# Node program of VectorE one tile deeper, node weights loaded during the edge stage, route constants set in the first stage

## The chip, the cores and the metric

The kernel runs on one core of a Trainium2 chip. The metric is the device time of the program in microseconds, the median of the runs shown; lower is better. Engines are called by the names of the profile: PE (TensorE), DVE (VectorE), ACT (ScalarE), POOL (GpSimd), SP (SyncE, which only issues DMAs). A name with a q (SPq, ACTq) is the engine's own instruction queue, in which DMA issues are recorded.

## What is computed

One graph layer on 6250 nodes with 256 features and 206,250 sorted edges (100,000 random ones, each in both directions, and a loop for each node). Cut to what matters:

```python
xn = _layernorm(x)
# two messages per edge, summed over edges at each node
m1 = segment_sum(relu((xn @ W1_1 + b1_1)[rows] + (xn @ W2_1 + b2_1)[cols]), rows)
m2 = segment_sum(relu((xn @ W1_2 + b1_2)[cols] + (xn @ W2_2 + b2_2)[rows]), cols)
gnn = relu((xn @ Wr + br) + (concat(m1, m2) @ Wo + bo))
# linear attention: layer-normed k and v per head, one 64x64 matrix per head
mix = (q @ (k.T @ v / S)) @ wo.T + bo
x = x + gnn + mix
# mixture of 8 experts, each token to the best one, at most 977 tokens per expert
x = x + ffn(_layernorm(x))       # gate logits, softmax, argmax, relu(x w1 + b1) w2 + b2
```

## The kernel before

The program is written engine by engine: each stage is a block in which every engine has its own instruction stream, and semaphores order them. There is no scheduler; the order is the one written. Blocks follow one another with a barrier between them. The stages, with the time at which each begins in the profiled execution:

- `project` (0 us): loads indices and x, builds index tables, layer-norms x, and computes the gather table by 50 tiles of 125 nodes. VectorE begins with a row of memsets; then it waits for the indices.
- `edges` (184 us): 404 steps, four to a window and two windows to a loop pass. GpSimd issues four indirect gathers per step (line 746), VectorE adds, ScalarE applies relu, PE sums by one-hot matmuls. SP loads the rows tables, stores the sums (msum), and at the start loads the small weights of the attention part, then, after the flag chain of VectorE has come to 11, the table `key`. Half-way, `fold` turns the sums for the attention into one matrix; the second half applies it and adds it to x_sb.
- `general`: a fallback that is skipped for these inputs.
- `nodes` (2251 us): 50 tiles of 125 nodes, described below.
- `route` (2461 us): softmax, argmax and slot numbers, nearly all on VectorE, which begins with 17 chained memsets (lines 1649 to 1651).
- `experts` (2503 us): 8 experts; gathers of tokens by GpSimd, matmuls on PE.

In `nodes`, `pipeline` unrolls the first and last steps and runs the rest in a hardware loop of four steps, so that buffers with four slots have constant numbers. In step s:

- SP loads tile s: the two message sums (`part`, named nparts, line 1428) and the product with Wr and the attention (`hk`, line 1429), each in two DMAs by partitions, four slots. In steps 4 and 5 it also loads the weights of experts 0 and 1 (`Expert.load`, lines 1722 to 1724, 2.1 MB each). Before step 0 it loads six weight and bias tensors (lines 1416 to 1421) and `b1r` (line 1432).
- PE multiplies tile s with Wo (`p_h`, line 1541), transposes part of tile s+1 (`p_mT`, line 1551), transposes the normalised row of tile s-1 (`p_xT`, line 1561) and multiplies tile s-2 with the gate weights (`p_g`, line 1570).
- VectorE, for tile s-1: `hb` = p_h + xw (line 1463), `xr` = max(hb, 0) + xb (1469), statistics (1471, 1473, giving `mv`), reciprocal of `std` (1478), normalised `xr` (1481); for tile s-3 the logits (1491).
- ScalarE: square root into `std` for tile s-1 (1504), copy `mT` of tile s+1 (1511), copy `x2T` of tile s-1 (1518), then four stores of tile s-1: the pair of rows to ntab (1522) and the residual row to out (1524), each in two DMAs by partitions.
- GpSimd: `xw` = hk + bias (1447) and `xb` = x_sb + bias (1449) of tile s, once VectorE has used those of tile s-2.

`xr` has four slots and VectorE may overwrite one when its stores have landed (`s_st`). `xw`, `xb`, `hb`, `mv`, `std`, `mT`, `x2T` and all PSUM tiles have two. One semaphore, `s_ln`, counts VectorE's chained instructions, four to a tile:

```python
            def step(s, c):
                b = c % 2
                if live(s - 1):
                    link = residual(s - 1, 1 - b, (c - 1) % 4)
                    normalise(s - 1, 1 - b, (c - 1) % 4, link)
```

## Time and profile before

| | us |
|---|---|
| median of 3 runs | 2999.74 (2999.26 to 3008.63) |
| the profiled execution, device time | 2999.8 |
| its span in the trace | 2998.0 |
| PE busy (share of the span) | 2535.0 (85%) |
| DVE busy | 2016.0 (67%) |
| POOL busy | 1800.6 (60%) |
| ACT busy | 1336.9 (45%) |

The span runs from the first to the last instruction of the trace. A share of busy time is a mean over stages with different limits: the edge stage is 2040 us of it, the node stage about 200.

### The profile page before, as it was taken

The page shows a single profiled execution, that of the slowest core. Times are in us where ns is not written, and L with a number is a line of the kernel's source. Part 1 is how long each engine was busy: PE and PEld are TensorE (multiplying, and loading weights), DVE is VectorE, ACT ScalarE, POOL GpSimd, SP SyncE. Part 2 cuts the span into 40 slices and gives each one's busy share as a digit, 9 for nine tenths or more (in the row PEclk, how much of TensorE's full clock was granted, in tenths as well). Part 3 has the DMA queues.
Part 4 walks back from the last instruction along what each step waited for, and adds up shares of the span by engine and source line. Part 5 has one row for each costly group of instructions (what it writes and reads, how often), then busy time and mean ns, then how long its engine had stood idle before and what let it go on. Part 6 is the DMA issues. An engine that isn't in the chain of part 4 may idle for free. (4 is left out here: it accounts for less than half of the span.)

```text
span 2998.0 us, 50565 instructions
## 1 busy us (share of the span) xinstructions
PE 2535.0 (85%) x12526; PEld 1010.1 (34%) x12526; DVE 2016.0 (67%) x4007; ACT 1336.9 (45%) x2127; POOL 1800.6 (60%) x1921
## 2 busy tenths in 40 slices
PE   4868988888888888888888888888876865999997
PEld 2322222222222222222222222222215653676675
DVE  6778888888887777788788887767654553222222
ACT  1225555555555555455555555555432321333333
POOL 2537777777777777677777777777753322223222
PEclk8989999999999999898889888899878987999999
DMA  8468888888888888788888888888857642124320
GB/s 204 142 202 257 254 251 257 255 253 255 252 249 255 255 257 255 239 264 258 262 264 262 257 263 264 261 259 264 264 183 238 205 144 56 58 70 118 75 58 1
DMA packets 268922, 632.83 MB, mean 211 GB/s; under 512 B 70293, under 2 KB 126102, under 8 KB 268853
## 3 DMA queue, kind: packets, MB, share of 16 engines
q0 software_dynamic: 139360, 500.09, 55.1%
q1 hardware_dynamic: 95481, 107.53, 11.3%
q10 hardware_dynamic: 34012, 24.39, 2.8%
q8 instruction: 31, 0.51, 0.1%
q14 instruction: 38, 0.31, 0.0%
HBM read 559.65 MB, written 78.18 MB: 213 GB/s over the span
## 5 line engine op out<-in xcount | busy, mean ns | idle before, releaser
L746 POOL DMA_INDIRECT gb<-gtab,gidx x1616 | 1533.6, 949 | 556.5 <-issue 457.8
L992 ACT ACTIVATE gb<-gb 128x1024 f32<-128x1024 f32 x808 | 851.0, 1056 | 785.2 <-DVE gb L821 749.0
L821 DVE TENSOR_TENSOR gb<-gb,p_bc 128x1024 f32<-128x1024 f32 x808 | 949.3, 1216 | 269.5 <-DMA gb<-gtab,gidx 130.7
L1077 PE MATMUL p_bc<-win,hotT 32*128 32x512 f32 x3232 | 763.3, 662 | 122.0 <-DVE gb L821 119.3
L1101 PE MATMUL p_win<-gb,edge_hot 128*32 128x512 f32 x3232 | 467.8, 650 | 2.2 <-ACT gb L992 2.2
L1077 PEld LDWEIGHTS p_bc<-win,hotT 32*128 32x128 f32 x3232 | 211.3, 187 | 629.5 <-DVE gb L821 528.3
L1088 PE MATMUL p_win<-ww,own 128*32 128x512 f32 x1616 | 232.1, 698 | 65.9 <-ACT wres L1002 52.0
L830 DVE SCALAR_TENSOR_TENSOR equal<-gb,p_op 128x512 bf16<-128x512 int16 x404 | 274.4, 679 | 0.0
L1808 POOL DMA_INDIRECT out<-y,slot_out x64 | 65.9, 1030 | 344.0 <-DVE y L1895 327.8
L1938 PE MATMUL p_y<-w,hT 128*128 128x256 f32 x1024 | 222.4, 380 | 0.7 <-ACT hT L1826 0.7
L1926 PE MATMUL p_hid<-tokT,w 128*128 128x512 f32 (+1 forms) x512 | 212.7, 576 | 0.9 <-DVE tokT L1864 0.9
L1938 PEld LDWEIGHTS p_y<-w,hT 128*128 128x128 f32 x1024 | 194.2, 190 | 27.2 <-ACT hT L1826 1.5
L1101 PEld LDWEIGHTS p_win<-gb,edge_hot 128*32 128x32 f32 x3232 | 83.4, 114 | 327.8 <-ACT gb L992 199.2
L850 DVE SCALAR_TENSOR_TENSOR same<-p_op,key_f 128x404 bf16<-128x404 f32 x256 | 147.8, 577 | 33.4 <-DVE same L850 33.3
L1826 ACT ACTIVATE hT<-p_hid,b1c 128x512 f32<-128x512 f32 (+1 forms) x128 | 83.9, 667 | 160.2 <-PE p_hid L1926 160.1
L1876 DVE TENSOR_TENSOR y<-p_y,b 128x256 f32<-128x256 f32 x64 | 27.2, 425 | 183.8 <-PE p_y L1938 183.8
L1108 PE MATMUL p_win<-wres,shift 128*128 128x512 f32 x200 | 147.8, 829 | 0.0
L1011 ACT COPY own<-keep 128x64 f32 x404 | 69.4, 241 | 172.7 <-issue 172.5
L1926 PEld LDWEIGHTS p_hid<-tokT,w 128*128 128x128 f32 x512 | 98.0, 192 | 111.6 <-issue 110.3
L1122 PE MATMUL p_kv<-wkv,edge_xc 128*125 128x512 f32 x200 | 106.3, 658 | 31.3 <-DVE kacc L879 17.7
L1088 PEld LDWEIGHTS p_win<-ww,own 128*32 128x32 f32 x1616 | 55.0, 119 | 217.6 <-issue 202.9
L1447 POOL TENSOR_TENSOR xw<-hk,bh 125x256 f32<-125x256 f32 x50 | 36.2, 725 | 139.3 <-DVE xr L1469 103.5
(266 smaller groups left out, 2215.5 us busy)
## 6 DMA issues: line engine op xcount, KB each, us to landing
gb<-gtab,gidx POOLq DMA_INDIRECT x1616
msum<-wres SPq DMA_DIRECT2D x388, 64.0 KB
w<-in_L_ffn_w SPq DMA_DIRECT2D x16, 1024.0 KB, 7.1
rows<-relrows SPq DMA_DIRECT2D x404, 32.0 KB
gtab<-gs SPq DMA_DIRECT2D x50, 224.0 KB
nparts<-msum SPq DMA_DIRECT2D x50, 224.0 KB
ntab<-xr ACTq DMA_DIRECT2D x50, 224.0 KB
hktab<-hkst SPq DMA_DIRECT2D x50, 112.0 KB
```

Of the source, the lines that this page charges most:

```text
L746: pool.indirect_dma_start(gb[:, c, s, :], None, tabs.gather, bass.IndirectOffsetOnAxis(gidx[:, b, s, c:c + 1], 0)).then_inc(s_g[c], 16)
L821: V.tensor_tensor(gb[:, c, u, 0:2 * D], gb[:, c, u, 0:2 * D], p_bc[:, u, :], ALU.add).then_inc(s_add, 1)
L830: V.scalar_tensor_tensor(equal[:, :, :], listed[:, c, :, :], 0.0, own_p[:, b, :, c:c + 1].to_broadcast([128, NS, NB]), ALU.add, ALU.is_equ ...
L850: V.scalar_tensor_tensor(same[:, 0:CUT], key_p, 0.0, key[:, bass.ds(off + (h * CUT + 1), CUT)], ALU.add, ALU.is_equal, accum_out=sacc[:, b ...
L992: S.activation(gb[:, c, u, 0:2 * D], gb[:, c, u, 0:2 * D], ACT.Relu).then_inc(s_relu, 1)
L1077: last = T.matmul(p_bc[:, u, :], hotT[strip, b, c * 128:(c + 1) * 128], win[strip, b, :], start=True, stop=True)
L1088: last = T.matmul(p_win[u * W:(u + 1) * W, b, :], own[:, u, k, :], ix.ww[:, k, :], start=(k == 0), stop=(k == 1))
L1101: last = T.matmul(p_win[u * W:(u + 1) * W, b, :], hot[:, b, u, c, :], gb[:, c, u, 0:2 * D], start=(c == 0), stop=final)
L1108: last = T.matmul(p_win[:, b, :], shift[:, :], wres[:, 1 - b, :], start=False, stop=not end)
L1122: last = T.matmul(p_kv[0:P, :], xc[:, k, :], wkv[:, k, :], start=(k == 0), stop=(k == 1))
L1926: last = nc.tensor.matmul(p_h[:, g % 4, 0:half.stop - half.start], w1[:, b, k, f * 128:(f + 1) * 128], tokT[:, k, half], start=(k == 0), s ...
L1938: last = nc.tensor.matmul(p_y[:, j % 2, 0:D], hT[:, f, j * 128:(j + 1) * 128], w2[:, b, f, :], start=(f == 0), stop=(f == F - 1))
```

## The change

VectorE's step now does the residual of tile s-1 and the normalising of tile s-2; the logits are those of tile s-4. A second semaphore, `s_nm`, counts the two instructions of `normalise`, and `s_ln` the two of `residual`. ScalarE still does std for tile s-1 and mT for tile s+1, but x2T and the stores for tile s-2; PE transposes the row of tile s-2 and multiplies tile s-3 with the gate weights. The pipelines run one step longer.

The node weights and biases are allocated for the whole kernel (`NodeWeights`). The gate weights and four broadcast biases are loaded by SP in the edge stage between the small attention weights and `key`; Wo is loaded after `fold`, into the room in which wq and woT stood until then. The constants of `route` are set in `project` by VectorE, ahead of its other memsets. To make room, scratch of the edge stage lies in the bias rows and in `sq`, and scratch of `experts` lies in x_sb, whose rows are no longer needed there.

```diff
@@ -78,6 +78,17 @@
         x_sb = sb(ctx, "x_sb", [128, TT, D])
         keep = sb(ctx, "keep", [128, TT, D])
 
+        nw = NodeWeights()
+        nw.wo = sb(ctx, "wo", [128, 4, D])
+        nw.gw = sb(ctx, "gw", [128, 2, NE])
+        nw.rows = sb(ctx, "brows", [128, 4 * D])
+        nw.bh = nw.rows[:, 0:2 * D].rearrange("p (k d) -> p k d", k=2)
+        nw.bm = nw.rows[:, 2 * D:3 * D]
+        nw.bg = sb(ctx, "bg", [128, NE])
+        nw.rank = sb(ctx, "rank", [128, 2, NE])
+        nw.ones = sb(ctx, "ones", [128, 128])
+        nw.s_w = sem("n_w")
+
         with ExitStack() as scope:
             ix = Index()
             ix.src = sb(scope, "src_c", [128, NT], I16)
...
@@ -362,6 +377,10 @@
         def _(dve):
             V = nc.vector
             V.memset(xT[:, :, N:TT * D // 2], 0.0).then_inc(s_tail, 1)
+            for e in range(NE):
+                V.memset(nw.rank[:, 0, e:e + 1], float(NE - e)).then_inc(s_tail, 1)
+                V.memset(nw.rank[:, 1, e:e + 1], float(e * CP)).then_inc(s_tail, 1)
+            V.memset(nw.ones[:, :], 1.0).then_inc(s_tail, 1)
             V.memset(zero[:, :], 0.0).then_inc(s_dv, 1)
             V.memset(eps[:, :], EPS).then_inc(s_dv, 1)
             V.memset(ix.ones[:, :], 1.0).then_inc(s_dv, 1)
...
@@ edges @@
-        same = sb(st, "same", [128, NT], BF16)
+        same = sb(st, "same", [128, CUT], BF16)
+        wide = nw.rows[:, :].bitcast(BF16)
...
-        wq = sb(st, "wq", [128, 2, D])
-        wo = sb(st, "woT", [128, 2, D])
+        wq, wo = nw.wo[:, 0:2, :], nw.wo[:, 2:4, :]
...
-        kpart = sb(st, "kpart", [128, 2, 2, HD])
+        kpart = sq[:, 0:4 * HD].rearrange("p (h k d) -> p h k d", h=2, k=2)
...
@@ -700,6 +719,10 @@
             sp.dma_start(wq[:, :, :], a["L0_mix_wq"].rearrange("(k p) n -> p k n", p=128)).then_inc(s_kw2, 16)
             sp.dma_start(wo[:, :, :], a["woT"].rearrange("(k p) n -> p k n", p=128)).then_inc(s_kw2, 16)
             sp.wait_ge(s_flag, 11)
+            sp.dma_start(nw.gw[:, :, :], a["L0_ffn_gate_w"].rearrange("(k p) n -> p k n", p=128)).then_inc(nw.s_w, 16)
+            for dst, name, n in ((nw.bh[:, 0, :], "L0_gnn_bo", D), (nw.bh[:, 1, :], "L0_gnn_br", D),
+                                 (nw.bm, "L0_mix_bo", D), (nw.bg[:, :], "L0_ffn_gate_b", NE)):
+                sp.dma_start(dst, a[name].unsqueeze(0).to_broadcast([128, n])).then_inc(nw.s_w, 16)
             spread_out(key, tabs.key)
 
             def turn(j, b):
@@ -720,6 +743,8 @@
                 turn(j, 1)
             turn(TT // 2, 0)
             turn(TT // 2, 1)
+            sp.wait_ge(s_fold, 2)
+            sp.dma_start(nw.wo[:, :, :], a["L0_gnn_Wo"].rearrange("(k p) n -> p k n", p=128)).then_inc(nw.s_w, 16)
             node_rows(TT // 2, 0, TT)
             with sp.Fori(TT // 2 + 1, PLAIN // 2) as j:
                 turn(j, 0)
...
@@ -1413,12 +1434,6 @@
 
         @block.sync
         def _(sp):
-            sp.dma_start(wo[:, :, :], a["L0_gnn_Wo"].rearrange("(k p) n -> p k n", p=128)).then_inc(s_w, 16)
-            sp.dma_start(gw[:, :, :], a["L0_ffn_gate_w"].rearrange("(k p) n -> p k n", p=128)).then_inc(s_w, 16)
-            for dst, name, n in ((bh[:, 0, :], "L0_gnn_bo", D), (bh[:, 1, :], "L0_gnn_br", D),
-                                 (bm[:, :], "L0_mix_bo", D), (bg[:, :], "L0_ffn_gate_b", NE)):
-                sp.dma_start(dst, a[name].unsqueeze(0).to_broadcast([128, n])).then_inc(s_w, 16)
-
             def step(s, c):
                 if live(s):
                     if again(s, 4):
@@ -1442,7 +1457,7 @@
                 if live(s):
                     if again(s):
                         pool.wait_ge(s_hb, s - 1)
-                        pool.wait_ge(s_ln, 4 * s - 7)
+                        pool.wait_ge(s_ln, 2 * s - 3)
                     pool.wait_ge(s_ld[c], 16 * (s - c) + 64)
                     pool.tensor_tensor(xw[0:P, b:b + 1, :], hk[0:P, c:c + 1, :], bh[0:P, 0:1, :],
                                        ALU.add).then_inc(s_xc, 1)
@@ -1464,16 +1479,18 @@
                 dve.wait_ge(s_xb, t + 1)
                 if again(t, 4):
                     dve.wait_ge(s_st[d], 16 * (t - d))
-                link = chain(dve, s_ln, 4 * t)
+                link = chain(dve, s_ln, 2 * t)
                 dve.wait_ge(s_hb, t + 1)
                 link(nc.vector.scalar_tensor_tensor(xr[0:P, d, 1, :], hb[0:P, b, :], 0.0, xb[0:P, b, :],
                                                     ALU.max, ALU.add))
                 link(nc.vector.bn_stats(stats[0:P, b, :], xr[0:P, d, 1, :]))
+                if again(t):
+                    dve.wait_ge(s_nm, 2 * t - 2)
                 dve.sem_inc(s_turn)
                 nc.vector.bn_aggr(mv[0:P, b, :], stats[0:P, b, :]).then_inc(s_var, 1)
-                return link
-
-            def normalise(t, b, d, link):
+
+            def normalise(t, b, d):
+                link = chain(dve, s_nm, 2 * t)
                 dve.wait_ge(s_std, t + 1)
                 link(nc.vector.reciprocal(std[0:P, b:b + 1], std[0:P, b:b + 1]))
                 if again(t, 4):
@@ -1484,23 +1501,24 @@
             def step(s, c):
                 b = c % 2
                 if live(s - 1):
-                    link = residual(s - 1, 1 - b, (c - 1) % 4)
-                    normalise(s - 1, 1 - b, (c - 1) % 4, link)
-                if live(s - 3):
-                    dve.wait_ge(s_gate, s - 2)
-                    nc.vector.tensor_tensor(logits[0:P, bass.ds(s - 3, 1), :], p_g[0:P, 1 - b:2 - b, 0:NE],
+                    residual(s - 1, 1 - b, (c - 1) % 4)
+                if live(s - 2):
+                    normalise(s - 2, b, (c - 2) % 4)
+                if live(s - 4):
+                    dve.wait_ge(s_gate, s - 3)
+                    nc.vector.tensor_tensor(logits[0:P, bass.ds(s - 4, 1), :], p_g[0:P, b:b + 1, 0:NE],
                                             bg[0:P, :].unsqueeze(1), ALU.add).then_inc(s_lg, 1)
-            pipeline(dve, step, TT, 1, TT + 2, 3, 4)
+            pipeline(dve, step, TT, 1, TT + 3, 4, 4)
 
         @block.scalar
         def _(act):
             def step(s, c):
-                b, d = c % 2, (c - 1) % 4
+                b, d = c % 2, (c - 2) % 4
                 t = s - 1
                 if live(t):
                     act.wait_ge(s_var, t + 1)
                     if again(t):
-                        act.wait_ge(s_ln, 4 * t - 4)
+                        act.wait_ge(s_nm, 2 * t - 2)
                     nc.scalar.activation(std[0:P, 1 - b:2 - b], mv[0:P, 1 - b, 1:2], ACT.Sqrt, bias=eps[0:P, :]
                                          ).then_inc(s_std, 1)
                 t = s + 1
@@ -1510,20 +1528,20 @@
                         act.wait_ge(s_h, t - 1)
                     nc.scalar.copy(mT[:, 1 - b, :, :].rearrange("p k n -> p (k n)"), p_mT[:, 1 - b, 0:4 * P]
                                    ).then_inc(s_mTc, 1)
-                t = s - 1
+                t = s - 2
                 if live(t):
                     act.wait_ge(s_xT, t + 1)
                     if again(t):
                         act.wait_ge(s_gate, t - 1)
-                    nc.scalar.copy(x2T[:, 1 - b, :, :].rearrange("p k n -> p (k n)"), p_xT[:, 1 - b, 0:2 * P]
+                    nc.scalar.copy(x2T[:, b, :, :].rearrange("p k n -> p (k n)"), p_xT[:, b, 0:2 * P]
                                    ).then_inc(s_xTc, 1)
-                    act.wait_ge(s_ln, 4 * t + 4)
+                    act.wait_ge(s_nm, 2 * t + 2)
                     for r in SPLIT:
                         act.dma_start(rows_n[r, bass.ds(t, 1), :], xr[r, d:d + 1, :, :].rearrange("p o k d -> p o (k d)")
                                       ).then_inc(s_st[d], 16)
                         act.dma_start(rows_o[r, bass.ds(t, 1), :], xr[r, d:d + 1, 1, :]).then_inc(s_st[d], 16)
             act.wait_ge(s_const, 2)
-            pipeline(act, step, TT, -1, TT, 1, 4)
+            pipeline(act, step, TT, -1, TT + 1, 2, 4)
             for c in range(4):
                 act.wait_ge(s_st[c], 64 * ((TT - c + 3) // 4))
 
@@ -1552,28 +1570,28 @@
                                                    part[0:P, d, k * 128:(k + 1) * 128],
                                                    ident[0:P, 0:P])
                     last.then_inc(s_mT, 1)
-                t = s - 1
+                t = s - 2
                 if live(t):
-                    pe.wait_ge(s_ln, 4 * t + 4)
+                    pe.wait_ge(s_nm, 2 * t + 2)
                     if again(t):
                         pe.wait_ge(s_xTc, t - 1)
                     for k in range(2):
-                        last = nc.tensor.transpose(p_xT[:, 1 - b, k * P:(k + 1) * P],
-                                                   xr[0:P, (c - 1) % 4, 0, k * 128:(k + 1) * 128], ident[0:P, 0:P])
+                        last = nc.tensor.transpose(p_xT[:, b, k * P:(k + 1) * P],
+                                                   xr[0:P, (c - 2) % 4, 0, k * 128:(k + 1) * 128], ident[0:P, 0:P])
                     last.then_inc(s_xT, 1)
-                t = s - 2
+                t = s - 3
                 if live(t):
                     pe.wait_ge(s_xTc, t + 1)
                     if again(t):
                         pe.wait_ge(s_lg, t - 1)
                     for k in range(2):
-                        last = nc.tensor.matmul(p_g[0:P, b, 0:NE], x2T[:, b, k, :], gw[:, k, :],
+                        last = nc.tensor.matmul(p_g[0:P, 1 - b, 0:NE], x2T[:, 1 - b, k, :], gw[:, k, :],
                                                 start=(k == 0), stop=(k == 1))
                     last.then_inc(s_gate, 1)
-            pipeline(pe, step, TT, -1, TT + 1, 2, 4)
-
-
-def route(nc, sem, sb, ps, upper, x_sb, keep, logits, slots):
+            pipeline(pe, step, TT, -1, TT + 2, 3, 4)
+
+
+def route(nc, nw, sem, sb, ps, upper, x_sb, keep, logits, slots):
 
 
     PARTS = 5
...
@@ -1645,10 +1662,6 @@
 
             def wide(v):
                 return v.unsqueeze(2).to_broadcast([P, TT, NE])
-            for e in range(NE):
-                link(V.memset(rank[:, 0, e:e + 1], float(NE - e)))
-                link(V.memset(rank[:, 1, e:e + 1], float(e * CP)))
-            link(V.memset(ones[:, :], 1.0))
             link(V.tensor_reduce(top, lg, AXX, ALU.max))
             V.tensor_tensor(tm, lg, wide(top), ALU.subtract).then_inc(s_shift, 1)
             dve.wait_ge(s_id, 2)
...
@@ -1739,10 +1752,8 @@
         tokT = sb(st, "tokT", [128, 2, CP])
         hT = sb(st, "hT", [128, F, CP])
         y = sb(st, "y", [128, J, D])
-        above = sb(st, "above", [128, 2 * D])
-        inf = sb(st, "inf", [128, 2, 2 * D])
-        odd = sb(st, "odd", [128, 2, 2 * D])
-        sub = sb(st, "sub", [128, 2, 2 * D])
+        above = x_sb[:, 0:2, :].rearrange("p t d -> p (t d)")
+        inf, odd, sub = (x_sb[:, t:t + 4, :].rearrange("p (b t) d -> p b (t d)", b=2) for t in (2, 6, 10))
         gatec = sb(st, "gatec", [128, 2, J])
         b1T = sb(st, "b1T", [128, NE * F])
         b1c = sb(st, "b1c", [128, F])
```

## Rows read from the trace of the kernel before

**Rows 1.** The page's costliest group: count, busy us, mean ns, idle before, releaser.

```profile
L746 POOL DMA_INDIRECT gb<-gtab,gidx x1616 | 1533.6, 949 | 556.5 <-issue 457.8
```

**Rows 2.** The chain of waits, its first piece: start, us, what.

```profile
2502.88 0.83 issue
```

**Rows 3.** Windows: PE, PEld, DVE, ACT, POOL busy (count); PE clock, DMA share, GB/s.

```profile
2262.00:2292.67 30.67, 23.86 (x112) 19.01 (x113) 12.63 (x40) 7.26 (x18) 11.30 (x16) 0.84 0.97 325
...
2292.67:2454.10 161.43, 130.99 (x775) 109.12 (x774) 94.57 (x302) 51.69 (x129) 59.60 (x84) 1.00 0.63 195
```

**Rows 4.** The tile hb: count, duration in ns min/median/max, first and last start.

```profile
L1463 DVE TENSOR_TENSOR hb<-p_h,xw x50: 420/425/426, 2268.4 to 2454.1; 125x256 f32<-125x256 f32 x50
```

**Rows 5.** The waits from 2285 to 2445 us: us in total, times, longest.

```profile
ACT std L1504 <- DVE mv L1473: 77.1, 41, 2.3
```

**Rows 6.** Timeline of two plain tiles: start, us, engine, line, idle before.

```profile
2334.78 0.42 DVE L1463 TENSOR_TENSOR hb<-p_h,xw 125x256 f32<-125x256 f32 x1
...
2336.38 0.18 DVE L1473 BATCH_NORM_AGGREGATE mv<-stats 125x2 f32<-125x6 f32 x1 [0.15 <-DVE stats L1471]
...
2337.09 0.29 ACT L1504 ACTIVATE std<-mv,eps 125x1 f32<-125x1 f32 x1 [1.75 <-DVE mv L1473]
...
2337.42 0.16 DVE L1478 RECIPROCAL std<-std 125x1 f32<-125x1 f32 x1 [0.86 <-ACT std L1504]
...
2338.09 0.43 PE L1561 MATMUL p_xT<-ident,xr 125*128 125x125 f32 x2 [0.55 <-DVE xr L1481]
...
2338.36 0.42 DVE L1463 TENSOR_TENSOR hb<-p_h,xw 125x256 f32<-125x256 f32 x1
...
2338.76 0.34 ACTq L1522 DMA_DIRECT2D ntab<-xr  x1
...
2340.71 0.29 ACT L1504 ACTIVATE std<-mv,eps 125x1 f32<-125x1 f32 x1 [1.78 <-DVE mv L1473]
```

**Rows 7.** Timeline of ScalarE at its loop's turn.

```profile
2357.67 0.33 ACTq L1522 DMA_DIRECT2D ntab<-xr  x1
...
2359.98 0.29 ACT L1504 ACTIVATE std<-mv,eps 125x1 f32<-125x1 f32 x1 [2.15 <-DVE mv L1473]
```

**Rows 8.** Timeline of the second and third tile.

```profile
2269.49 1.99 PE L1541 MATMUL p_h<-wo,mT 128*125 128x256 f32 x8 [0.66 <-ACT mT L1511]
...
2271.32 0.59 PE L1551 MATMUL p_mT<-ident,nparts 125*128 125x125 f32 x4
...
2271.95 0.58 ACT L1511 COPY mT<-p_mT 128x500 f32<-128x500 f32 x1 [1.48 <-PE p_mT L1551]
...
2272.58 1.99 PE L1541 MATMUL p_h<-wo,mT 128*125 128x256 f32 x8 [0.45 <-ACT mT L1511]
```

**Rows 9.** Timeline of the node stage's start; the seventh tile's last load and use.

```profile
2251.75 0.42 SPq L1416 DMA_DIRECT2D wo<-in_L_gnn_Wo  x1
...
2255.45 0.54 SPq L1432 DMA_DIRECT2D b1r<-in_L_ffn_b  x1
...
2278.74 0.50 SPq L1429 DMA_DIRECT2D hk<-hktab  x1
...
2287.77 0.65 PE L1551 MATMUL p_mT<-ident,nparts 125*128 125x125 f32 x4 [1.85 <-DMA hk<-hktab]
```

**Rows 10.** Timeline from the last store of the node stage into route.

```profile
2459.32 0.39 ACTq L1524 DMA_DIRECT2D out<-xr  x1
...
2461.45 1.28 ACT L1618 ACT_TABLE_LOAD   x1 [3.07 <-PEq L1366]
...
2461.52 0.06 DVE L1649 MEMSET rank<- 128x1 f32 x1 [1.85 <-PEq L1366]
...
2463.74 0.57 DVE L1652 TENSOR_REDUCE col<-logits 125x50 f32<-125x400 f32 x1
```

**Rows 11.** Timeline of the edge stage's start, one gather.

```profile
194.07 2.18 POOL L746 DMA_INDIRECT gb<-gtab,gidx  x1 [0.30 <-issue]
```

**Rows 12.** Timeline of VectorE in the first stage, after its memsets.

```profile
9.98 1.09 DVE L380 CAST keep<-keep 128x1664 f32<-128x1664 int32 x1 [7.40 <-DMA keep<-in_dst]
```

39 lines of the change are left out of this document (18 added, 21 removed).

## The prediction

> **What bounds the kernel now.** I read the page first. Its costliest group is the gather of the edge stage: 1616 indirect DMAs of 949 ns with 557 us of idle between them [rows 1], so about 2040 of 2998 us go at GpSimd's issue pitch. The change touches that stage only with a few loads. The chain of waits starts at 2502.88 [rows 2], at the gathers of the expert stage: it says nothing of the node stage before it. So I went to the node stage by windows and by timeline. Its 50 tiles take from 2268.4 to 2454.1 us, counted at the add that makes hb [rows 4]. The windows split this at the seventh add: up to 2292.67 the DMA engines are 0.97 busy (two experts' weights are loading), then 43 tiles follow in 161.43 us, 3.754 us each, with DMA at 0.63 and TensorE's granted clock at full speed (2.4 GHz) [rows 3]. In that stretch no engine is full: PE is busy 81%, VectorE 59%.
>
> The waits name a ring instead: 77.1 us of ScalarE waiting for VectorE's mv, before std [rows 5]. The timeline gives the ring [rows 6]: std starts 2337.09; reciprocal and the normalising xr follow on VectorE; p_xT starts on PE 2338.09 (1.00 later), takes 0.43, then ScalarE copies x2T and issues its first store 2338.76 (0.67 later); four stores pass before the next std at 2340.71 (1.95 later). Sum 3.62, the pitch of a plain tile. mv was ready at 2336.56, 0.53 before its std: what held std were the stores in front of it on ScalarE. Every fourth tile ScalarE turns its loop: from first store to std 2.31 instead of 1.95 [rows 7]. That and VectorE's own turn make 3.75 of 3.62.
>
> **The change part by part.** *The deeper program* takes std, reciprocal, normalise and p_xT out of one another's way: normalise of a tile now follows the residual of the next, and PE and ScalarE handle that tile one step later. The ring of 3.62 is gone. What is late next:
> - PE with ScalarE's mT copy. The early tiles, where the old ring had not closed yet, show it: p_h 2269.49, p_mT 2271.32 (1.83), copy of mT 2271.95 (0.63), next p_h 2272.58 (0.63): 3.09 us [rows 8]. p_xT and p_g lie in the 1.26 between p_mT and p_h. No order change touches this ring.
> - ScalarE alone: the mT copy starts 0.63 behind p_mT; x2T must wait for p_xT, which ends 0.59 + 0.43 behind p_mT's start [rows 8, 6], and the first store comes 0.24 after that end (2338.52 to 2338.76), at 1.26; std 1.95 later, 3.21; the next mT copy after std's 0.29 and a gap of 0.04, 3.54; the ring is 3.54 - 0.63 = 2.91. At the turn it is 2.91 + 0.36 = 3.27, which exceeds 3.09 by 0.18 once in four tiles.
> - VectorE: hb to mv 1.60, mv 0.18, reciprocal to the next hb 0.94 [rows 6]: 2.72. It waits for nothing it used to wait for. The wait added before mv is for a normalise that VectorE itself finished a step earlier; behind it is queued only VectorE's own work.
> - GpSimd: two adds of 0.71 (59.60 us for 84 records [rows 3]), released by the same xr as before; 1.4 to 1.5 a tile.
>
> So 3.09 + 0.18/4 = 3.14; rings so close to one another jitter, and I take 3.15. Bounds: 3.09 below; above, 3.27 if every tile's stores were as slow as at a turn. 43 x (3.754 - 3.15) = -26.0 (-28.5 to -20.8).
>
> *The weights out of the node stage.* SP issues six DMAs from 2251.75 before b1r at 2255.45 [rows 9]: everything behind them on SP, the tile loads first, starts 3.7 earlier. Until the seventh tile the stage is DMA-bound, so their 0.94 MB count too: at the 325 GB/s of that stretch [rows 3] 2.9 us. Both say about the same, and they are one gain and not two: SP's loads of the seventh tile, issued at 2278.74 and landed at 2287.77, move by 3.0 to 3.7. I take -3.7; ends -2.0 (a stretch that is DMA-bound may hand on less) and -4.7 (the first tile lands sooner with an empty queue).
>
> *Their new place.* gw and four broadcasts go into SP's queue behind the small weights of the edge stage, ahead of key. SP took 3.7 us for the six [rows 9], so key comes at most 3.7 later, and VectorE wants it only after the first pair of windows, 32 gathers of 1.25 us after the stage's start: hidden. The rows load and the msum stores behind it come later still. Not free is the DMA traffic: while such loads run, one gather issue took 2.18 instead of 0.95 [rows 11], and GpSimd's pitch is the path. Wo follows at mid-stage, 512 KB past a queue that waits on stores anyway. Between 0 and +3, I take +0.5. The nearest row says 1.2, while more than twice the bytes of the new broadcasts were loading.
>
> *Route's memsets.* VectorE starts them at 2461.52 and its first reduction at 2463.74 [rows 10]: 2.2 us straight on the path. In the first stage VectorE idles 7.4 us for the index loads [rows 12], so 17 memsets are covered, were they even the same 2.2; ScalarE's first zero stores leave as much later, and nothing reads them for tens of us. What is late next in route is ScalarE's table load, 2461.45 to 2462.73 [rows 10]; the exponential can start about when it ends. -2.2, ends -2.2 and -1.9.
>
> *The tail.* The last tile now passes one step more: ScalarE puts the four stores of tile 48 (about 1.9) between std and x2T of tile 49, where before they lay ahead of std. Part is hidden by the normalise of tile 49, which waits its turn as well. I take +1.5, ends +0.5 and +2.0.
>
> *Aliases.* Experts' scratch in x_sb, and the shared scratch of the edge stage, change no instruction: 0.
>
> Sum: -26.0 - 3.7 + 0.5 - 2.2 + 1.5 = -29.9 from the profiled execution's 2999.8 (span 2998.0 and 1.8 around it), which is the median of 2999.74 within 0.1. **2970.** Its own bounds: -28.5 - 4.7 - 2.2 + 0.5 = -35 (2965), and -20.8 - 2.0 - 1.9 + 2.0 + 3.0 = -20 (2980).
>
> **The rivals.** *A: the stores become the ring.* xr has four slots. Stores now start a step later, and the slot must be free as early as before. With P the pitch and hb of tile t at 0: p_mT of tile t+3 starts at 2P - 0.2, the first store at 2P + 1.1, the last is issued at 2P + 3.0, and the slot is overwritten at 4P + 0.5. Landing may take L = 2P - 2.5 = 3.8 us at 3.15. For: in the DMA-bound stretch a load issued at 2278.74 was used 9 us later [rows 9], and the DMA share goes from 0.63 to 0.75. Against: the last store of the stage is issued at 2459.32 and the next stage begins at 2461.45 [rows 10], so unloaded L is at most 2.1 with the barrier in it. L = 4.3 gives P = 3.4 and a saving of 15.2 + 3.9: 2981. L = 5 gives 3.75, nothing but the fixed parts: 2996. The Trainium skill speaks for this rival: in "DMA: Bandwidth & Descriptors", "Anatomy of one DMA — SWDGE (gpsimd) path", it puts most of a fixed cost of about 2 us into the receipt from the target memory and calls HBM the heaviest. By that rule L is at least 2 in every tile; the row of 2.1 agrees, and with 2 alone the stores would bind only below P = 2.3, so the sum stands.
>
> *B: ScalarE's issue stretches.* With more traffic its four stores take as long as at a turn in every tile: P about 3.35 with jitter and turns, 2999.8 - 17.4 - 3.9 = 2978.5. For: they do so at turns [rows 7]. Against: the plain tile of rows 6, at the same traffic as that turn, takes 1.95.
>
> *C: slower.* The edge stage's pitch of 0.949 + 0.30 us [rows 1] grows. The new tiles move gb, gidx and their neighbours in SBUF, and five broadcasts and Wo cross the gathers. 1616 gathers need only 0.024 us more each to turn -30 into +9 (3009); at 0.0185 the gain is gone. For: a gather can be stretched, 1.2 us once [rows 11]. Against: stretched ones stand alone, where loads ran; no row shows a lasting one.
>
> The Trainium skill has a rule that could make such a case inside the node stage: "SBUF — State Buffer", "Who interferes with whom", says that a VectorE instruction with two SBUF inputs and a GpSimd one that reads SBUF exclude one another. The only such VectorE instruction is the residual's xr, and GpSimd's pair of adds starts at its end and needs 1.5 of 3.15, so by the rule too nothing meets and the sum would be the same; no row of before can show the new overlap.
>
> *D: the change does not do what it says:* std still waits behind the stores and the pitch stays. Only fixed parts remain, 2996. Rows 6 speak against it: normalise no longer stands between std and p_xT.
>
> **How the numbers follow.** Forecast 0.68; B 0.14; A 0.11; D 0.04; C 0.03. The range must hold 8 in 10: from 2963 (a little under the forecast's end) to 2986, which takes in B and the near half of A. What this measurement can tell from no change is about 0.3%, 9 us: faster means under 2990.8. Faster 0.92, same 0.05 (far half of A, D, part of C), slower 0.03.
>
> **What would show it.** The pitch of hb between the seventh and last tile: 3.1 to 3.2 if right, 3.3 and more with ScalarE's stores longer for B, waits of VectorE's xr for a DMA for A. ScalarE's wait for mv should all but vanish, and PE's p_h should start right after the mT copy. Node stage to the first reduction of route: about 30 us shorter. The edge stage, first to last gather, should hold within 2 us; if it does not, C is what happened. The first p_mT should start near 2258.5 instead of 2262.7. I am wrong if the pitch is above 3.3 or the edge stage moves.

## The result and the profile after

| | before | after |
|---|---|---|
| median, us | 2999.5 (2998.24 to 3008.63, 4 runs) | 2970.47 (2964.79 to 2972.74, 4 runs) |
| the profiled execution | 2999.8 | 2972.68 |
| its span | 2998.0 | 2970.9 |

The ratio is 0.9898 [0.9875, 0.992]: 29 us less by the medians, and by the interval 24 to 37, where the prediction said 2970 and 2963 to 2986. The page of the changed kernel (share of the span, instructions; then the group that answers to [rows 1]: count, busy us, mean ns, idle before, releaser):

```profile
PE 2531.0 (85%) x12526; PEld 1013.7 (34%) x12526; DVE 2022.1 (68%) x4007; ACT 1333.1 (45%) x2127; POOL 1801.6 (61%) x1921
...
L771 POOL DMA_INDIRECT gb<-gtab,gidx x1616 | 1535.1, 950 | 559.5 <-issue 459.8
```

The shares say nothing of the gain: each engine is as busy as before. The gathers have kept their 950 ns and their idle time. The node stage shows it, in the two windows that answer to [rows 3] (PE, PEld, DVE, ACT, POOL busy, clock, DMA share, GB/s), block start to seventh hb and seventh to last:

```profile
2260.00:2296.30 36.30, 25.27 (x106) 19.89 (x107) 13.57 (x39) 6.88 (x17) 11.27 (x16) 0.74 0.87 283
2296.30:2430.07 133.77, 128.03 (x776) 112.50 (x775) 100.69 (x301) 48.92 (x129) 59.21 (x84) 1.00 0.76 236
```

The same 43 tiles take 133.77 us instead of 161.43, 3.11 each. PE has gone from 81% to 96% of the stretch. VectorE's busy time grew from 94.57 to 100.69 for the same instructions, which the prediction did not have. The waits from 2290 to 2400, beside [rows 5] (us in total, times, longest; PEld is PE's loading of weights):

```profile
POOL xw L1462 <- DVE xr L1484: 56.9, 33, 2.3
ACT std L1522 <- DVE xr L1498: 52.5, 32, 2.2
ACT mT L1529 <- PE p_mT L1569: 16.7, 28, 3.8
...
PEld p_h L1559 <- ACT mT L1529: 5.4, 26, 0.3
```

The 77.1 us of ScalarE for mv are gone from the list, but not the idle time in front of std: 52.5 us in 32 tiles are now put down to VectorE's normalise. That is not what holds std. It needs the mv of its own tile and the normalise of two tiles before it, both long done; in the timeline ScalarE's queue issues its four stores from 2341.10 to 2342.91, and std follows at 2343.10, as before the change. ScalarE's slack shows elsewhere, in its wait of 0.26 before the mT copy. PE waits 0.2 or 0.3 for that copy, in 26 tiles. The timeline beside [rows 6] and [rows 8] shows the ring of PE and the mT copy, and what had grown on VectorE:

```profile
2341.20 1.99 PE L1559 MATMUL p_h<-wo,mT 128*125 128x256 f32 x8
...
2343.03 0.59 PE L1569 MATMUL p_mT<-ident,nparts 125*128 125x125 f32 x4
...
2343.34 0.42 DVE L1478 TENSOR_TENSOR hb<-p_h,xw 125x256 f32<-125x256 f32 x1
...
2343.66 0.57 ACT L1529 COPY mT<-p_mT 128x500 f32<-128x500 f32 x1 [0.26 <-PE p_mT L1569]
...
2344.29 1.99 PE L1559 MATMUL p_h<-wo,mT 128*125 128x256 f32 x8
...
2345.09 0.72 POOL L1464 TENSOR_TENSOR xb<-x_sb,brows 125x256 f32<-125x256 f32 x1
...
2345.29 0.67 DVE L1498 TENSOR_SCALAR xr<-xr,mv,std 125x256 f32<-125x256 f32 x1
...
2346.32 0.42 DVE L1478 TENSOR_TENSOR hb<-p_h,xw 125x256 f32<-125x256 f32 x1
```

1.83 from p_h to p_mT, 0.63 to the copy, 0.63 to the next p_h: 3.09, the three steps of [rows 8] to the hundredth. The rows at 2345.09 and 2345.29 are the surprise: normalise took 0.41 before and takes 0.67 while GpSimd adds beside it. And the second hb, 2.98 behind the first, shows no wait for PE: VectorE's own loop is nearly as long as the ring.

The stages of these two executions and of the ten of the experiments, in us. The start of the node block (SP's first DMA in it) tells when the edge stage was over; "head" is from there to the seventh hb, "43 tiles" seventh to last hb, "tail" last hb to the first reduction of route, with route's memsets where they are still in route:

| kernel | node block starts | head | 43 tiles | tail | span |
|---|---|---|---|---|---|
| before | 2251.75 | 40.92 | 161.42 | 9.65 | 2998.0 |
| after | 2260.02 | 36.28 | 133.77 | 8.14 | 2970.9 |
| program only | 2260.35 | 38.27 | 133.7 | 10.67 | 2975.5 |
| moves only | 2252.98 | 38.88 | 162.16 | 7.16 | 2995.4 |
| p_mT first | 2257.52 | 39.93 | 131.96 | 8.11 | 2972.2 |
| both adds late | 2254.87 | 39.56 | 136.56 | 8.11 | 2971.5 |
| experts' loads in route | 2261.81 | 30.22 | 133.49 | 8.38 | 2970.4 |
| the same, node loads in nodes | 2254.21 | 34.93 | 133.9 | 8.16 | 2968.8 |
| xb add late | 2260.1 | 40.27 | 133.5 | 8.16 | 2977.6 |
| p_mT first, xb add late | 2260.12 | 39.45 | 123.17 | 8.13 | 2968.1 |
| all three edits | 2249.32 | 26.1 | 123.55 | 8.12 | 2939.0 |
| after, once more | 2249.34 | 39.81 | 133.67 | 8.13 | 2963.0 |

Route, from that reduction to the first gather of the experts, took 39.9 to 40.1 in each; experts, the rest of the span, 491.9 to 497.6. With the experts' loads in route it has 491.9, 496.5 and 497.6, mean 495.3; in the nine others 492.0 to 497.2, mean 494.0: no clear order.

### The profile page after: what moved, and what is told of

It is laid out like the page before. It is cut to its first block and busy times, and to the rows that moved or that the text cites. A ratio compares the mean times of both kernels' runs of the same rounds, so it can differ in the third digit from the quotient of the medians.

```text
span 2970.9 us, 50545 instructions
## 1 busy us (share of the span) xinstructions
PE 2531.0 (85%) x12526; PEld 1013.7 (34%) x12526; DVE 2022.1 (68%) x4007; ACT 1333.1 (45%) x2127; POOL 1801.6 (61%) x1921
## 5 line engine op out<-in xcount | busy, mean ns | idle before, releaser
L1113 PE MATMUL p_win<-ww,own 128*32 128x512 f32 x1616 | 222.8, 673 | 65.6 <-ACT wres L1027 52.0
L1844 ACT ACTIVATE y<-y,gatec 128x256 f32<-128x256 f32 x64 | 32.5, 508 | 181.4 <-DVE y L1887 181.4
```

The source lines that it names most:

```text
L1113: last = T.matmul(p_win[u * W:(u + 1) * W, b, :], own[:, u, k, :], ix.ww[:, k, :], start=(k == 0), stop=(k == 1))
```

## The experiments

The experiments ran on three chips, on which the kernel before had medians of 3002.37 to 3006.04. Each ratio is against the kernel before on its own chip, so ratios compare across experiments and medians only within a chip. By their intervals *moves only* lies clear of the changed kernel on the one side and *all three edits* on the other, and nothing else; the other readings rest on the stage table, where each stage is one execution.

**The halves of the change.** *Program only*: the programs of nodes as changed; the six loads, the 17 memsets and all buffers as before. From the changed kernel:

```diff
-        nw = NodeWeights()
...
-            sp.wait_ge(s_fold, 2)
-            sp.dma_start(nw.wo[:, :, :], a["L0_gnn_Wo"].rearrange("(k p) n -> p k n", p=128)).then_inc(nw.s_w, 16)
...
+            sp.dma_start(wo[:, :, :], a["L0_gnn_Wo"].rearrange("(k p) n -> p k n", p=128)).then_inc(s_w, 16)
...
+            link(V.memset(ones[:, :], 1.0))
```

> The deeper program alone: weights loaded at the start of the node stage and memsets in route, as before. Theory (the pitch of the 43 steady tiles falls from 3.75 to 3.11 us because of the program alone): -27.7 us there, +0.8 in the tail, so about 2972.5 us, and hb from the seventh to the fiftieth tile in 133 to 135 us. Rival (the moved loads cost the first two stages 8 us, which the profile of after shows, and the fixed gains are eaten by them): also 2972.5, so this run tells the rival only by its first two stages: they must end as in before, at 2251.8. Rival (the pitch needs the emptier queues): 138 us and more for the 43 tiles, 2977 or above.

Measured: 2977.61 (2970.71 to 2981.87), ratio 0.9911 [0.9891, 0.9931]. The 43 tiles have the whole gain, 133.7. The pitch needs neither the moved loads nor the moved memsets. The tail is 10.67, 2.5 above that of after. And the node block starts at 2260.35 though no load and no memset was moved: the later start of after (2260.02) can come without any price of the moves.

*Moves only*: the loads, memsets and aliases of the change, with the programs of before. From the changed kernel:

```diff
-                    residual(s - 1, 1 - b, (c - 1) % 4)
-                if live(s - 2):
-                    normalise(s - 2, b, (c - 2) % 4)
...
+                    link = residual(s - 1, 1 - b, (c - 1) % 4)
+                    normalise(s - 1, 1 - b, (c - 1) % 4, link)
```

> Loads, memsets and aliases moved, VectorE's program as before. If the 8 us by which the node stage starts later in the profile of after (2.8 in the first stage, 5.5 in the edge stage) come from the moved loads and memsets: 2999.5 + 8.3 - 4.6 (start of the node stage) - 2.2 (route) = about 3001, and the node stage starts near 2260. If they are the scatter of the edge stage from one execution to the next: 2999.5 - 6.8 = about 2993, and the node stage starts anywhere within some us of 2252. The prediction's own figure for these parts was -5.4 with the first stages at +0.5: 2994.

Measured: 3002.9 (2993.8 to 3014.76), ratio 0.9997 [0.9981, 1.0012]: at most 6 us of gain, most likely one, where the parts of my sum that it holds (-3.7, +0.5, -2.2) come to -5.4. The interval is -5.7 to +3.6 us, so -5.4 lies near its end but inside. The memsets are gone from the path (tail 7.16, 2.5 less than before). The head is 38.88: 2.0 less than before, whose program is the same, and 0.6 more than in *program only*, with the loads in place. So the -3.7 for the weights is in doubt.

**What bounds the pitch.** *p_mT first*: in PE's step the transposes of tile s+1 go ahead of the product of tile s, so that the mT copy runs beside p_h.

```diff
-                if live(s):
-                    pe.wait_ge(s_mTc, s + 1)
...
-                    last.then_inc(s_h, 1)
                 t = s + 1
...
                     last.then_inc(s_mT, 1)
+                if live(s):
+                    pe.wait_ge(s_mTc, s + 1)
...
+                    last.then_inc(s_h, 1)
```

> The changed kernel with PE's transposes of the next tile's part moved ahead of p_h, so that the copy of mT lies under p_h. Theory (the steady pitch of 3.10 is the ring p_h, p_mT, copy of mT): the ring is gone, the next bounds are PE alone at 2.88, ScalarE at 2.91 plus its turns and VectorE at about 3.0, so the 43 tiles take 129 to 131 us instead of 133.8 and the kernel about 2966 to 2967. Rival (stores on ScalarE or VectorE's own loop hold the pitch): 133 to 134 us and 2970, unchanged.

Measured: 2972.12, ratio 0.9898 [0.9875, 0.9922]; 43 tiles in 131.96, short of the 129 to 131 expected, and the median did not move. Breaking the ring of PE and ScalarE shortened the stretch by 1.8 us only; another loop stands at once. Its timeline:

```profile
2342.69 0.72 POOL L1464 TENSOR_TENSOR xb<-x_sb,brows 125x256 f32<-125x256 f32 x1
...
2342.89 0.67 DVE L1498 TENSOR_SCALAR xr<-xr,mv,std 125x256 f32<-125x256 f32 x1
...
2343.88 0.42 DVE L1478 TENSOR_TENSOR hb<-p_h,xw 125x256 f32<-125x256 f32 x1
...
2346.82 0.42 DVE L1478 TENSOR_TENSOR hb<-p_h,xw 125x256 f32<-125x256 f32 x1
```

Hb to hb is 2.94, and VectorE waits for no other engine in it. My 2.72 for its loop lacked the 0.26 of the longer normalise; with it the sum gives 2.98. Nor is 2.94 the mean: every fourth tile, where VectorE turns its own loop, takes 3.39, and the mean of a tile is 3.09.

*Both adds late*: GpSimd's two adds of tile s also wait for the normalise of tile s-3, the one that VectorE does right after the xr of tile s-2.

```diff
                         pool.wait_ge(s_ln, 2 * s - 3)
+                    if again(s, 3):
+                        pool.wait_ge(s_nm, 2 * s - 4)
```

> The changed kernel with GpSimd's two adds of tile s also waiting until VectorE has normalised tile s-3. In after the normalising instruction takes 0.67 us in the median instead of 0.41. Theory (it is held by GpSimd's adds, which lie beside it since the change): it returns to 0.41 in nearly all tiles; the adds now lie beside the next residual, whose xr has two inputs in SBUF and should grow from 0.42 to 0.6 or more where an add is running. Time about as after, 2970, within 2 us, since VectorE has slack. Rival (the longer duration comes from something else, its operands or the loop): it stays at 0.67.

Measured: 2970.5, ratio 0.9884 [0.9863, 0.9905]; 43 tiles 136.56. Every instance of the two instructions (duration in ns, least, median, most), here, in the changed kernel, and with only xb late:

```profile
L1500 DVE TENSOR_SCALAR xr<-xr,mv,std x50: 411/412/416, 2272.8 to 2433.7; 125x256 f32<-125x256 f32 x50
...
L1486 DVE SCALAR_TENSOR_TENSOR xr<-hb,xb x50: 424/832/969, 2266.3 to 2431.6; 125x256 f32<-125x256 f32 x50
```

```profile
L1498 DVE TENSOR_SCALAR xr<-xr,mv,std x50: 411/672/952, 2277.8 to 2432.7; 125x256 f32<-125x256 f32 x50
...
L1484 DVE SCALAR_TENSOR_TENSOR xr<-hb,xb x50: 424/425/427, 2271.3 to 2430.6; 125x256 f32<-125x256 f32 x50
```

```profile
L1500 DVE TENSOR_SCALAR xr<-xr,mv,std x50: 411/414/416, 2276.6 to 2436.5; 125x256 f32<-125x256 f32 x50
...
L1486 DVE SCALAR_TENSOR_TENSOR xr<-hb,xb x50: 424/425/426, 2271.9 to 2434.4; 125x256 f32<-125x256 f32 x50
```

The stretch follows the add: with the adds behind the normalise it goes from normalise to xr, and doubles it, and with only xb behind it neither is hit, since the one add is over before the next xr begins. That the longer duration comes from the add beside it is thus shown, and not only seen. The rows of both instructions side by side, from the run with both adds late:

```profile
2342.79 0.73 POOL L1466 TENSOR_TENSOR xb<-x_sb,brows 125x256 f32<-125x256 f32 x1
2342.90 0.90 DVE L1486 SCALAR_TENSOR_TENSOR xr<-hb,xb 125x256 f32<-125x256 f32 x1
```

The add keeps its 0.73; xr, begun 0.11 later, ends 0.28 behind the add's end. GpSimd was first, and VectorE pays. It pays in the pitch, too: the 43 tiles take 2.8 us more than in the changed kernel. The expectation's "since VectorE has slack" failed; that the median stayed at 2970 shows only that 2.8 us are less than what one kernel's runs differ by. The Trainium skill, "SBUF — State Buffer", "Who interferes with whom", names both cases: a VectorE instruction with two SBUF inputs, and a tensor_scalar, which can go into a mode that takes GpSimd's port pair. This case's traces agree, 0.43 to 0.83 and 0.41 to 0.67.

*xb add late*: as above, but the wait stands between the two adds, ahead of xb (the count is the same, so here too it is the normalise of tile s-3, where the expectation says s-2).

```diff
                                        ALU.add).then_inc(s_xc, 1)
+                    if again(s, 3):
+                        pool.wait_ge(s_nm, 2 * s - 4)
                     pool.tensor_tensor(xb[0:P, b:b + 1, :], x_sb[0:P, bass.ds(s, 1), :], bm[0:P, :].unsqueeze(1),
```

> The changed kernel, but GpSimd waits for the normalise of tile s-2 between its two adds: xw beside statistics as now, xb only behind the normalise. Theory (the stretch of normalise from 411 to 672 ns comes from the xb add beside it; PE with the mT copy bounds the pitch): normalise back to 411, xr stays at 425 because xb starts behind it, and the 43 tiles stay at 133.8 +-0.7, as VectorE had slack. Rival 1 (VectorE's stretched normalise is what bounds the pitch): the 43 tiles fall to 132 or less. Rival 2 (any delay of GpSimd reaches the next xr): they grow by 2 us or more, as in the run where both adds waited (136.56).

Measured: 2972.16, ratio 0.9881 [0.9862, 0.9901]; normalise 414 ns, 43 tiles 133.5 against 133.77 and 133.67. So in the changed kernel the longer normalise cost next to nothing, and the two rivals fall. But that does not show slack on VectorE, as the loops below do.

*p_mT first, xb add late*, the two edits shown above together:

> Both: PE transposes the part of tile s+1 (p_mT) ahead of the product p_h of tile s, and GpSimd's xb add waits for the normalise. With the transpose first alone the 43 tiles took 131.96 (plain pitch 2.93), less gain than the 129 to 131 I expected. Theory (there VectorE's loop with the stretched normalise was the bound): with normalise at 0.41 the loop of VectorE loses 0.26, the plain pitch goes to 2.75 to 2.85, and the 43 tiles to 124 to 129. Rival 1 (ScalarE alone, at 2.91 and 3.27 at its turns, bounds it): 131 to 132.5, no change. Rival 2 (PE, 2.6 busy a tile with its gaps, bounds it): as rival 1, but PE shows no wait for the mT copy or for normalise.

Measured: 2966.51 (2960.2 to 2971.06), ratio 0.9861 [0.9839, 0.9882]; 43 tiles in 123.17, 2.86 each, a little below the 124 I gave as the lower end. Two edits that give 1.8 and 0.2 alone give 10.5 together. The loops tell why. From the eleventh to the forty-seventh hb (36 tiles, nine turns of the hardware loop), mean us of a tile, of its normalise and its xr, and in how many tiles hb waited over 0.1 us for p_h:

| kernel | tile | normalise | xr | hb waited for p_h |
|---|---|---|---|---|
| after | 3.107 | 0.670 | 0.425 | 11 |
| p_mT first | 3.091 | 0.668 | 0.425 | 0 |
| xb add late | 3.106 | 0.413 | 0.425 | 36 |
| p_mT first, xb add late | 2.877 | 0.412 | 0.426 | 10 |
| both adds late | 3.197 | 0.412 | 0.788 | 0 |

With the longer normalise VectorE's loop alone is 3.09 (second row); without it PE's ring alone is 3.11 (third row), and every hb waits. The changed kernel has both, 0.02 apart, so either edit alone uncovers the other. The timeline:

```profile
2340.08 0.42 DVE L1480 TENSOR_TENSOR hb<-p_h,xw 125x256 f32<-125x256 f32 x1
2340.61 0.43 DVE L1486 SCALAR_TENSOR_TENSOR xr<-hb,xb 125x256 f32<-125x256 f32 x1
...
2342.00 0.41 DVE L1500 TENSOR_SCALAR xr<-xr,mv,std 125x256 f32<-125x256 f32 x1
...
2342.60 0.73 POOL L1466 TENSOR_TENSOR xb<-x_sb,brows 125x256 f32<-125x256 f32 x1 [0.76 <-DVE xr L1500]
2342.81 0.42 DVE L1480 TENSOR_TENSOR hb<-p_h,xw 125x256 f32<-125x256 f32 x1
2343.37 0.43 DVE L1486 SCALAR_TENSOR_TENSOR xr<-hb,xb 125x256 f32<-125x256 f32 x1
...
2345.67 0.42 DVE L1480 TENSOR_TENSOR hb<-p_h,xw 125x256 f32<-125x256 f32 x1 [0.19 <-PE p_h L1572]
```

Hb to hb is 2.73, VectorE's own loop as I had summed it (2.72), and 2.86 with a short wait for p_h. The ring of ScalarE alone that the prediction put at 2.91 is not there: its sum let x2T wait for a p_xT behind p_mT, and here p_xT (2339.80) runs ahead of p_mT (2340.42).

**Where the gain of the weights went.** The prediction took 3.7 us off the head. Seven executions with the loads moved and the experts' loads in place have heads of 36.28 to 40.27, mean 39.2; the two with the loads at the start of nodes have 40.92 and 38.27, mean 39.6. What is left is 0.4, with two executions on one side and a spread of 4 on the other: a gain of some 2 us is not excluded, 3.7 is unlikely.

The rows divide it. The seventh tile's p_mT starts when that tile's last load lands: 36.0 and 34.9 us after the block's start with the loads in place, 31.5 to 34.7 with them moved, mean 33.2. So the load did come earlier, by 2.3. What took most of it back lies behind it: from that p_mT to the seventh hb 4.9 and 3.3 us with the loads in place, 4.8 to 5.8 in the five moved ones with PE's order unchanged. The second execution of the changed kernel is a long one (start, us, what, idle before and releaser):

```profile
2254.63 1.07 PE L1569 MATMUL p_mT<-ident,nparts 125*128 125x125 f32 x4 [19.02 <-DMA hk<-hktab]
...
2265.53 6.18 SPq L1737 DMA_DIRECT2D b<-in_L_ffn_b  x1
...
2277.98 0.42 DVE L1478 TENSOR_TENSOR hb<-p_h,xw 125x256 f32<-125x256 f32 x1
...
2283.36 1.09 PE L1569 MATMUL p_mT<-ident,nparts 125*128 125x125 f32 x4 [7.33 <-DMA hk<-hktab]
...
2285.37 3.75 PE L1559 MATMUL p_h<-wo,mT 128*125 128x256 f32 x8
2288.92 0.62 PE L1569 MATMUL p_mT<-ident,nparts 125*128 125x125 f32 x4
```

The first tiles are early. The last of the expert-weight loads holds SP's queue for 6.18 us, where most others take 0.3 to 0.6, and the loads of the seventh tile are issued behind it. PE waits 7.33 us for them; in [rows 9] that wait was 1.85. And after it p_h takes 3.75 us instead of 1.99. The same product in the kernel before, and in *program only* with its p_mT:

```profile
2289.08 3.55 PE L1541 MATMUL p_h<-wo,mT 128*125 128x256 f32 x8
```

```profile
2295.28 0.65 PE L1555 MATMUL p_mT<-ident,nparts 125*128 125x125 f32 x4 [2.34 <-DMA hk<-hktab]
2296.59 1.99 PE L1545 MATMUL p_h<-wo,mT 128*125 128x256 f32 x8
```

So the long product is no mark of the change: the kernel before has it too, and only *program only* does not. The windows around the second p_mT row of the long execution show the clock (third from the end):

```profile
2283.36:2288.90 5.54, 5.54 (x18) 4.69 (x19) 0.17 (x1) 1.14 (x3) 2.77 (x4) 0.50 0.53 167
2289.15:2300.00 10.85, 10.32 (x66) 9.12 (x65) 8.38 (x24) 4.26 (x11) 4.64 (x7) 1.00 0.69 212
```

The granted clock is 0.50, the lower level of 1.2 GHz, in a stretch in which PE is busy throughout, right after it sat idle for 7.33 us. So this wait cost its own length and about 2.5 more (5.56 to the next p_mT instead of 3.09). In the kernel before, after a wait of 1.85, it is 4.70 to the next p_mT and so 1.6 more; in *program only*, after 2.34, it is 3.14 and so next to nothing. With two executions on one side, how much of the lost gain is the clock stays open.

*Experts' loads in route*: the changed kernel, with the weights of experts 0 and 1 loaded by SP at the start of route.

```diff
-                if isinstance(s, int) and s in (4, 5):
-                    ex.load(sp, s - 4, s - 4)
...
+        @block.sync
+        def _(sp):
+            ex.load(sp, 0, 0)
+            ex.load(sp, 1, 1)
```

> The changed kernel, but the weights of experts 0 and 1 (4.2 MB) are loaded by SP at the start of the route block instead of in steps 4 and 5 of the node stage. Theory (the head start of the node weights is spent in the DMA-bound stretch): in the changed kernel the first hb came 5.85 us sooner after the block's start, the seventh only 4.64 or, in the runs since, 1 to 2; with no expert weights in the queue the stretch up to the seventh hb is no longer bound by DMA, and goes from 36 to 40 us to 31 to 33. The 43 tiles after it stay at 133.8 +-1, route at 40.0 and experts at 493 +-1, since 4.2 MB at the 325 GB/s of that stretch is 13 us of the 40 of route. Total 4 to 7 us below the changed kernel. Rival 1 (another thing than DMA bounds the first tiles): up to the seventh hb stays at 36 or more. Rival 2 (the weights come too late, or disturb route): route or experts grow by 2 us or more and eat the gain.

Measured: 2966.71 (2961.09 to 2972.14), ratio 0.9861 [0.9841, 0.988]; head 30.22. Its window:

```profile
2261.80:2292.03 30.23, 21.68 (x106) 17.69 (x107) 13.77 (x40) 6.58 (x16) 11.27 (x16) 0.79 0.63 178
```

The head is below the 31 to 33 expected. The DMA share is 0.63 instead of 0.87, and PE waits for a tile's load only at the first. Route still took 40.0: 4.2 MB fit beside it. Experts took 496.5, 3.8 more than in after, which by its number is the second rival; but two kernels with the loads in nodes have 495.6 and 497.2, so one execution does not decide it.

*The same with the node loads at the start of nodes*:

```diff
+            sp.dma_start(nw.wo[:, :, :], a["L0_gnn_Wo"].rearrange("(k p) n -> p k n", p=128)).then_inc(nw.s_w, 16)
+            sp.dma_start(nw.gw[:, :, :], a["L0_ffn_gate_w"].rearrange("(k p) n -> p k n", p=128)).then_inc(nw.s_w, 16)
...
```

> As the experiment with the expert weights in route, and the six node weights and biases loaded by SP at the start of the node block again, as in the kernel before. Theory: without the DMA-bound stretch the six loads cost all of what they take on SP and in the queue, so block start to seventh hb is longer than in the experiment without them by 5 to 6 us (the 5.85 by which the first hb moved), 36.5 to 39. Rival (SP's issue alone counts): longer by 3.7. Rival (they cost nothing, the stretch hides them): within 1.

Measured: 2974.95 (2966.33 to 2982.15), ratio 0.9894 [0.9876, 0.9913]; head 34.93. Now the six loads cost 4.71 us of head, and 8 us between the medians, each of them uncertain by about 6. The 4.71 lies between the 3.7 of the rival (SP's issues alone) and the 5 to 6 I expected, and meets neither exactly. It is one pair of executions, but it is as large as the whole gain predicted for the weights, and it was not to be seen with the expert weights in the head.

**All of it.** *All three edits*: p_mT first, xb add late, experts' loads in route, as in the diffs above.

> The changed kernel with three edits together: p_mT ahead of p_h on PE, GpSimd's xb add behind the normalise, and the weights of experts 0 and 1 loaded in route. Theory (the gains lie in different stretches and add up): block start to seventh hb 28 to 31 us (30.2 with the experts' loads in route alone, and the shorter pitch acts in its last tiles), the 43 tiles 122 to 125 (123.17), route 40.0; 6 to 9 and 10.6 us, so 15 to 18 us below the changed kernel, about 2954 to 2958, ratio about 0.984. Rival 1 (at the shorter pitch the tile loads or stores become the bound once the head is not DMA-bound, as four slots then have to turn in 11.5 us): a wait of VectorE's xr or of PE's p_mT for a DMA, and 43 tiles of 126 or more. Rival 2 (experts grow by what route takes up): experts at 498 or more.

*After, once more*, beside it on the same chip:

> The changed kernel itself, once more, on the chip of the run beside it: it gives the difference to the version with all edits directly, and a second execution of each stage. If the 8.3 us by which the edge stage began and ended later in the first profiled execution are the execution's own scatter, the node block starts anywhere from 2250 to 2262 again; if they are a lasting cost of the moved loads and memsets, it starts at 2260 or later. The node stage from seventh to last hb 133.5 to 134; head 36 to 40.

Measured: 2953.43 (2940.75 to 2958.33), ratio 0.9835 [0.9813, 0.9857], and 2969.68 (2964.73 to 2972.55), ratio 0.9889 [0.9871, 0.9907]: 16 us below the changed kernel, as expected, and the ranges of the two kernels' runs do not meet. The tiles are at 123.55, and the head at 26.1, better than the 28 to 31 I gave. Neither rival came: experts took 491.9, and the longest waits of VectorE and PE from 2290 to 2400 are

```profile
DVE mv L1490 <- DVE stats L1486: 9.0, 38, 0.2
DVE hb L1478 <- PE p_h L1570: 3.6, 10, 0.4
PEld p_xT L1579 <- issue: 5.7, 9, 0.7
```

and none in that stretch is for a DMA. The second execution of the changed kernel started its node block at 2249.34, a little below the 2250 to 2262 I gave, with 133.67 for the 43 tiles and a head of 39.81: the 8.3 us of the first were scatter.

## Why the prediction was right

*Pitch, -26.0; measured -27.7.* That the old ring goes with the deeper program was right: *program only* has the whole gain. The ring named as next was right too, in its three steps, and with VectorE out of the way it alone gives 3.11 (*xb add late*). Of the 0.06 a tile that I had added to 3.09 for the turn of ScalarE's loop and jitter, 0.02 came: the pitch is 3.11 and not 3.15.

*VectorE 2.72 a tile: 0.37 too little.* "The only such VectorE instruction is the residual's xr, and GpSimd's pair of adds starts at its end" was wrong. I read the rule for two-input instructions and passed over its line on tensor_scalar; the normalise had moved to where xb is added. That is 0.26. The rest is VectorE's turn of the hardware loop, which I named for the old pitch and left out here: without the stretch a tile takes 2.73 to 2.76 where it is plain and 2.88 in the mean. The two overlap in part, and the loop came to 3.09, just under PE's 3.11. That it stayed under is luck: the slack of 0.4 that the prediction gave VectorE was 0.02.

*Weights, -3.7; measured -4.64 in the profiled pair, and about -0.4 in the mean.* This is the term that the runs do not bear out. The sum took the earlier start and the fewer bytes as "one gain" that moves the seventh tile's loads "by 3.0 to 3.7", and all that follows with them. The loads moved by 2.3 in the mean, and the seventh hb by about 0.4: a stretch whose end is set by a queue behind 4.2 MB handed on less, and PE was slower behind the wait. The stated lower end, -2.0, named the first reason ("a stretch that is DMA-bound may hand on less"); the second is not in the prediction. The first hb came 5.86 earlier in the profiled pair, and 5.4 in the mean of the seven.

*Their new place, +0.5; nothing found.* The node block starts at 2256.2 in the mean of nine executions with the loads in the edge stage and 2255.4 in the mean of three without; single ones lie 2249 to 2262, so a price below some 7 us would not show. The +8.3 of the profiled pair would have looked like rival C; *program only*, with nothing moved, has +8.6. By [rows 1] and the page after, the mean gather took 949 and 950 ns.

*Memsets, -2.2; measured -2.5, and the tail, +1.5; measured +1.0.* The four kernels with and without each divide them: taking the memsets out shortens the tail by 2.5 with the old program (9.65 to 7.16) and with the new one (10.67 to 8.14), and the deeper program lengthens it by 1.0 both times. The memsets' own 2.2 are in it; what the other 0.3 are stays open. The tail is between the ends given, the memsets are just beyond theirs.

The sum by means is -27.7 - 0.4 + 0.8 - 2.5 + 1.0 = -28.8, and the medians say -29.0, with an interval too wide to confirm the small terms. In the profiled pair the span fell by 27.1: -4.6 in the head, -27.7, -1.5 in the tail, and the scatter of +8.3 ahead of the node block and -1.6 in experts. The prediction's -29.9 came close partly by luck: a pitch gain 1.7 too small, a tail 0.5 too dear and memsets 0.3 too cheap stood against a head gain 3.3 too large and 0.3 in the new place. By its own working it was right in the mechanism of its main term and not in each term.

The rivals: A (stores) did not come: xr waited for a store once between 2290 and 2400, 1.8 us, and with all three edits, at 2.87 us a tile, not at all. (The section cited for A is about the path of GpSimd's DMAs, and these stores are ScalarE's; no run shows a floor of 2 us for them.) B did not come: the DMA share rose from 0.63 to 0.76, and from first store to std it is 2.00 (2341.10 to 2343.10), where it was 1.95. D fell with the pitch. C: see above.

## What to carry to other kernels

When a loop's ring is broken, list the next rings with the instructions where they will then stand, and look up for each that now lies beside GpSimd whether it shares a port with it; two loops as close as the two here (3.11 and 3.09, each with its turns counted in) must be broken together, or neither edit shows its gain. A load taken out of a stretch that waits for a deep DMA queue can be worth little until the queue is shorter: look first at what stands in front of the load that the stretch ends with. A wait that the list puts down to an engine need not be for that engine: look in the timeline at what the waiting engine's own queue was doing. And what lies in other stages scatters by more than such edits are worth (the node block's start by 12.5 us here), so read an edit's price from its own stage and from several executions.

## What the runs showed of the hardware

- A normalise of 256 elements with two pointer scalars (mean and deviation of each row) went from 0.41 to 0.67 us in the median, up to 0.95, beside a GpSimd add, and an xr with two SBUF inputs from 0.43 to 0.83, up to 0.97; the add stayed at 0.73 in the median. The waits view has no entry for it: it shows only as a longer instruction.
- After 7.33 us without work PE ran at a granted clock of 0.50 for a whole tile at full load, and p_h took 3.75 instead of 1.99 us. In the kernel before p_h took 3.55 after a wait of 1.85; in *program only* it took 1.99 after one of 2.34. What decides between them no run here shows.
- Behind 4.2 MB of expert weights SP's last issue took 6.18 us in the second execution of the changed kernel and 4.75 in the kernel before (from 2271.51), where most others took 0.3 to 0.6, and held the tile loads behind it. Why the seventh tile's loads landed 31.5 us after the block's start in one execution of the changed kernel and 34.0 in the other is left open.
